# An AdaLN block's kernel: a new order for the first two batches and for the last hidden step, with GpSimd's weight splits placed without pauses

## The diff under test

The first batch has functions of its own (`qk_scale_first`, `exp_first`, `tanh_q_first`, `kv_first`, `y_first`, `Y_first`): k's scale is made before q's, exp and tanh read PSUM, GpSimd makes the numerator times (1 + tanh q), and y is made and transposed in two halves. The gates and rows of the modulation are copied out of PSUM by ScalarE and not by VectorE, and their products stand at other places of TensorE's order. The 24 `keep_clock` matmuls between Q and S are gone. GpSimd's wait for the first batch's T ahead of its splits is gone; chunk 4 goes to GpSimd and chunk 2 to VectorE. In the second batch's turn T, y, X and the second layernorm stand elsewhere. The last hidden step of the last batch is made in halves of 256, its low part by VectorE, and the last output is stored in halves.

```diff
-VECTOR_LO = (0, 1, 4)
+VECTOR_LO = (0, 1, 2)
...
@@ sync: loads of the fill @@
-            chunks(0, 1, 2)
+            chunks(0, 1, 2, 3, 4)
             load_x(at(1))
-            chunks(3, 4, 5)
+            chunks(5)
             sp.dma_start(wgate, wmod_dram[2]).then_inc(wgate_loaded, 16)
-            chunks(6)
-            load_xT(at(0))
-            load_xT(at(1))
-            chunks(7, 8)
+            chunks(6, 7, 8)
             sp.wait_ge(h_done, TPB)
             load_x(at(2))
-            chunks(9, 10, 11, 12, 13)
+            chunks(9, 10, 11)
+            load_xT(at(1))
+            load_xT(at(0))
+            chunks(12, 13)
             sp.wait_ge(h_done, TPB * 2)
             load_x(at(3))
             chunks(14)
             sp.wait_ge(mod_ps, 1)
             load_wrow(1)
-            chunks(15, 16, 17, 18, 19)
+            chunks(15)
             store_rows(0)
-            chunks(20)
+            chunks(16)
             sp.wait_ge(rows_stored[0], 16)
             load_rows1(2)
-            chunks(21)
+            chunks(17)
             store_rows(1)
-            chunks(22)
+            chunks(18, 19)
             sp.wait_ge(rows_stored[1], 16)
             load_rows2(0)
-            chunks(23)
+            chunks(20, 21, 22, 23, 24)
             sp.wait_ge(x1_ready, KD)
             load_xT(at(2))
-            chunks(24)
+            chunks(25)
             sp.wait_ge(h_done, TPB * 3)
             load_rows1(3)
             load_x(at(4))
-            chunks(25)
+            chunks(26)
             sp.wait_ge(h2_done, TPB)
             load_rows2(1)
-            chunks(26)
             sp.wait_ge(h_done, TPB * 4)
             load_rows1(4)
             sp.wait_ge(x1_ready, KD * 2)
...
@@ sync: the last store @@
             store(at(NBATCH - 2))
-            store(at(NBATCH - 1))
+            B = at(NBATCH - 1)
+            for f in range(KD):
+                sp.wait_ge(out_half, f + 1)
+                sp.dma_start(out_dram[B[0], :, f, :], x1T[:, B[2], f, :]).then_inc(out_stored[B[2]], 16)
             for k in range(2):
-                sp.wait_ge(out_stored[k], 16 * (NBATCH // 2))
+                sp.wait_ge(out_stored[k], 16 * (NBATCH // 2 + k))
 
 
         @block.gpsimd
...
@@ gpsimd: new functions @@
+            def qk_scale_first():
+
+                for s, ready in ((1, rk_ready), (0, rqk_ready)):
+                    pool.wait_ge(arg_ready, 2 - s)
+                    inv_sqrt(rqk[:, :, s], qk_arg[:, :, s], TPB, ready)
+
+            def kv_first():
+
+                kv = tok[:, 0, :, 2 * D:3 * D]
+                pool.wait_ge(kvc_ready, 1)
+                pool.tensor_tensor(kv, y_sb[:, 0, :].unsqueeze(1).to_broadcast([P, TPB, D]), kv,
+                                   ALU.add).then_inc(kv_ready, 1)
+                pool.wait_ge(kv_ready, 1)
+                pool.wait_ge(th1_ready, TPB)
+                pool.tensor_tensor(kv, kv, tok[:, 0, :, 0:D], ALU.mult).then_inc(gkv_ready, 1)
 
...
@@ gpsimd: order @@
-            split(2)
+            split(3, 4)
             ln1_scale(1)
             rms_scale(at(0))
-            split(3)
-            qk_scale(0)
-            pool.wait_ge(cum_ps, 1)
-            split(5, 6)
+            split(5)
+            qk_scale_first()
+            split(6, 7)
+            kv_first()
+            ln1_scale(2)
+            split(8)
             rms_scale(at(1))
-            split(7, 8)
             qk_scale(1)
             split(9, 10)
             low(s_step(0, 0), 0)
@@ -470,16 +512,15 @@
             low(s_step(0, 1), 1)
             split(12)
             low(s_step(0, 2), 2)
-            split(13)
+            split(13, 14)
             low(s_step(0, 3), 3)
-            split(14)
-            ln1_scale(2)
             split(15)
             b = 1
+            split(16)
             low(s_step(b, 0), 0)
-            split(16, 17)
+            split(17)
+            ln2_scale(0)
             low(s_step(b, 1), 1)
-            ln2_scale(0)
             split(18)
...
             split(26)
+            low(g_step(0, 3), 3)
             ln2_scale(1)
...
@@ scalar: new functions @@
+            def exp_first():
+
+                se.wait_ge(rk_ready, 1)
+                for t in range(TPB):
+                    se.activation(tok[:, 0, t, D:2 * D], up_ps[t][:, D:2 * D], ACT.Exp,
+                                  scale=rqk[:, t, 1:2]).then_inc(w_ready, 1)
+
+            def tanh_q_first():
+                se.wait_ge(rqk_ready, 1)
+                for t in range(TPB):
+                    se.activation(tok[:, 0, t, 0:D], up_ps[t][:, 0:D], ACT.Tanh,
+                                  scale=rqk[:, t, 0:1]).then_inc(qk_out, 1)
+
+            def kv_first():
+
+                se.wait_ge(qk_out, TPB)
+                for t in range(TPB):
+                    q = tok[:, 0, t, 0:D]
+                    se.activation(q, q, ACT.Copy, bias=1.0).then_inc(th1_ready, 1)
+                se.wait_ge(gate_ps, 1)
+                se.activation(gate_raw[:, :, :].rearrange("p m b -> p (m b)"), gt_ps[1][:, 0:2 * KD * NBATCH],
+                              ACT.Copy, scale=0.5).then_inc(gate_step, 1)
+                se.wait_ge(den_ready, 1)
+                se.activation(y_sb[:, 0, :], home(0)[:, D:2 * D], ACT.Copy).then_inc(kvc_ready, 1)
+
+            def rows_part(r):
+                se.wait_ge(mod_ps, r + 1)
+                se.activation(rows_sb[r][:, 0:D], acc_o[0:NBATCH, 0:D], ACT.Copy, scale=0.5).then_inc(row_step, 1)
+                se.activation(rows_sb[r][:, D:2 * D], acc_o[0:NBATCH, D:2 * D], ACT.Copy, scale=0.5,
+                              bias=1.0).then_inc(row_step, 1)
+
...
@@ scalar: order @@
             hT_hi_part(at(0))
+            rep_part(1)
             h_squares(at(0))
-            split(3, 4, 5)
-            qk_part(at(0), 0, 0)
-            qk_part(at(0), 1, 1)
+            split(5, 6)
+            qk_squares(at(0), 0, 0)
+            split(7)
+            qk_squares(at(0), 1, 1, (1, 0))
+            exp_first()
+            tanh_q_first()
+            ww_hi_part(at(0))
             hT_hi_part(at(1))
-            exp_part(at(0))
+            split(8)
+            kv_first()
             h_squares(at(1))
-            split(6)
-            ww_hi_part(at(0))
+            rows_part(0)
             qk_part(at(1), 0, 0)
-            tanh_q_part(at(0))
-            split(7)
-            qk_part(at(1), 1, 1)
+            qk_squares(at(1), 1, 1)
+            yT_hi_part(at(0))
             v_out_part(at(1), 0, 0)
             v_out_part(at(1), 1, 1)
-            split(8, 9, 10)
-            yT_hi_part(at(0))
+            qk_out_part(at(1), 1, 1)
+            split(9)
+            rows_part(1)
             exp_part(at(1))
-            tanh_q_part(at(1))
-            se.wait_ge(gate_ps, 1)
             tanh_s(0, 0)
-            split(11)
-            high(s_step(0, 0), 0)
+            split(10)
             ww_hi_part(at(1))
             tanh_s(0, 1)
-            split(12)
+            high(s_step(0, 0), 0)
+            split(11)
+            tanh_q_part(at(1))
             high(s_step(0, 1), 1)
-            split(13)
             tanh_s(0, 2)
+            split(12, 13)
...
@@ scalar: the tail @@
             h2T_hi_part(b)
-            for s in range(STEPS):
+            for s in range(LAST):
                 tanh_g(b, s)
                 high(g_step(b, s), s)
+            se.wait_ge(alo_ready, g_step(b, LAST) - 1)
+            for k in range(2):
+                se.wait_ge(gt_last, k + 1)
+                se.activation(act[:, LAST % NACT, half(k)], gt_end[k][:, half(0)], ACT.Tanh,
+                              scale=0.5).then_inc(th_last, 1)
+            for k in range(2):
+                se.wait_ge(a_last, k + 1)
+                se.activation(a_hi[:, LAST, half(k)], act[:, LAST % NACT, half(k)], ACT.Copy).then_inc(ahi_last, 1)
...
@@ vector: new functions @@
+            def qk_args_first():
+
+                ve.wait_ge(ems_ready, 2)
+                for s, f in ((1, 1.0), (0, 4.0)):
+                    ve.wait_ge(sq_done, 2 * TPB - s)
+                    ve.scalar_tensor_tensor(out=qk_arg[:, :, s], in0=qk_sq[:, :, s], scalar=f / D,
+                                            in1=ems[:, 0, :, s], op0=ALU.mult, op1=ALU.add).then_inc(arg_ready, 1)
+
+            def y_first():
+
+                ve.wait_ge(cum_ps, 1)
+                ve.scalar_tensor_tensor(out=den[:, :, :], in0=home(0)[:, 0:D].unsqueeze(1).to_broadcast([P, TPB, D]),
+                                        scalar=EPS_DEN, in1=tok[:, 0, :, D:2 * D],
+                                        op0=ALU.add, op1=ALU.add).then_inc(den_ready, 1)
+                for t in range(TPB):
+                    rec_part(at(0), t)
+                ve.wait_ge(gkv_ready, 1)
+                for t, ready in enumerate((y_half, y_ready)):
+                    ve.wait_ge(rec_done, t + 1)
+                    ve.tensor_tensor(y_sb[:, t, :], den[:, t, :], tok[:, 0, t, 2 * D:3 * D],
```

(232 more changed lines are left out.)

35 lines of the change are left out of this document (12 added, 23 removed).

## The computation

```python
mod = (silu(c) @ wmod).reshape(16, 6, 1, 256)
sa, ca, ga, sb, cb, gb = the six parts of mod
ga, gb = (each kept in sign, its size at least 0.25)
h = layernorm(x) * (1 + ca) + sa
q, k, v = split(rms(h) @ w_qkv.T);  q = rms(q);  k = rms(k);  w = exp(k)
y = sigmoid(q) * cumsum(w * v) / (cumsum(w) + 1e-6)      # along the tokens
u, g = split(y @ w_swiglu.T)                              # hidden size 1024
x = x + ga * (h + (u * silu(g)) @ w_out.T)
h = layernorm(x) * (1 + cb) + sb
x = x + gb * ((silu(h @ w_gate.T) * (h @ w_up.T)) @ w_down.T)
```

## The kernel as it stood

| | before |
|---|---|
| time, median of 3 | 691.45 us |
| time of the profiled execution | 693.24 us |
| its span | 691.4 us |
| TensorE matmuls busy (share of the span) | 669.5 us (97%) |
| VectorE busy | 497.0 us (72%) |
| ScalarE busy | 298.6 us (43%) |
| GpSimd busy | 262.3 us (38%) |
| mean granted clock of TensorE | 0.989 |

### One profiled run, no edit

One profiled execution on the slowest core, in us unless ns is written; L12 is line 12 of the kernel. 1 busy time (PEld: TensorE's weight loads), 2 busy tenths in 40 slices (PEclk: granted clock), 3 DMA queues, 4 the chain that ended last, 5 costly groups with the idle time before them and its releaser, 6 DMA issues.

```text
span 691.4 us, 14603 instructions
## 1 busy us (share of the span) xinstructions
PE 669.5 (97%) x5359; PEld 648.9 (94%) x5359; DVE 497.0 (72%) x948; ACT 298.6 (43%) x671; POOL 262.3 (38%) x225
## 2 busy tenths in 40 slices
PE   8899869999999999999999999999999999999997
PEld 6678769999999999999999999999999999999996
DVE  5688776867778687776778777777877777575452
ACT  5643644435354443535344353535445353533231
POOL 4645654332433333243333334333333433232232
PEclk9999989999999999999999999999999999999999
DMA  8243100011110001101100100100010000000000
GB/s 316 66 143 126 56 31 33 16 32 46 31 46 30 30 15 39 37 30 46 30 30 15 45 31 30 46 30 30 15 46 30 15 30 15 17 17 16 17 16 15
DMA packets 15785, 29.52 MB, mean 43 GB/s; under 512 B 1904, under 2 KB 1904, under 8 KB 15760
## 3 DMA queue, kind: packets, MB, share of 16 engines
q1 hardware_dynamic: 15760, 29.19, 12.7%
HBM read 24.92 MB, written 4.26 MB: 42 GB/s over the span
## 4 chain that ended last, share of the span: by engine, by line
PE 88%; DVE 6%; POOL 2%; issue 1%; ACT 1%; DMA 1%; POOLq 0%; SPq 0%; DVEq 0%; ACTq 0%
PE bank L1141 16%; PE bank L1143 16%; PE bank L1142 16%; PE bank L1166 8%; PE bank L1168 8%; PE bank L1167 8%; PE bank L1220 3%; PE bank L1242 3%; PE bank L1240 3%; PE bank L1241 3%; PE bank L1276 1%; PE bank L1264 1%; POOL w_lo L278 1%; POOL a_lo L406 1%; DVE den L883 1%
## 5 line engine op out<-in xcount | busy, mean ns | idle before, releaser
L406 POOL TENSOR_TENSOR a_lo<-act,a_hi 128x512 fp32r<-128x512 f32 x128 | 172.3, 1346 | 352.0 <-ACT a_hi L533 352.0
L533 ACT ACTIVATE a_hi<-act 128x512 fp32r<-128x512 f32 x128 | 80.8, 632 | 187.1 <-DVE act L771 187.1
L1166 PE MATMUL bank<-a_hi,w_hi 128*128 128x256 f32 x512 | 144.4, 282 | 2.3 <-POOL a_lo L406 1.9
L1141 PE MATMUL bank<-h2T_hi,w_hi 128*128 128x256 f32 x512 | 146.2, 285 | 0.0
L1141 PE MATMUL bank<-yT_hi,w_hi 128*128 128x256 f32 x512 | 143.7, 281 | 0.8 <-issue 0.8
L1143 PE MATMUL bank<-h2T_hi,w_lo 128*128 128x256 f32 x512 | 143.7, 281 | 0.0
L1142 PE MATMUL bank<-h2T_lo,w_hi 128*128 128x256 f32 x512 | 143.6, 280 | 0.0
L1143 PE MATMUL bank<-yT_hi,w_lo 128*128 128x256 f32 x512 | 143.0, 279 | 0.0
L1142 PE MATMUL bank<-yT_lo,w_hi 128*128 128x256 f32 x512 | 143.0, 279 | 0.0
L1168 PE MATMUL bank<-a_hi,w_lo 128*128 128x256 f32 x512 | 143.0, 279 | 0.0
L767 DVE SCALAR_TENSOR_TENSOR act<-act,bank 128x512 f32<-128x512 f32 x128 | 86.8, 678 | 78.0 <-ACT act L528 77.1
(11 more groups left out here) (109 smaller groups left out, 1039.1 us busy)
## 6 DMA issues: line engine op xcount, KB each, us to landing
rows<-mod_rows SPq DMA_DIRECT2D x30, 256.0 KB, 3.0
stage<-weights SPq DMA_DIRECT2D x27, 256.0 KB, 4.6
x_sb<-x SPq DMA_DIRECT2D x16, 256.0 KB, 2.8
base<-xT SPq DMA_DIRECT2D x16, 256.0 KB, 2.6
outT<-x1T SPq DMA_DIRECT2D x16, 256.0 KB, 2.1
x1T<-wmod SPq DMA_DIRECT2D x2, 512.0 KB, 3.6
act<-wmod SPq DMA_DIRECT2D x1, 512.0 KB, 6.8
mod_rows<-h_sb SPq DMA_DIRECT2D x1, 32.0 KB, 4.3
```

The source lines that it names most:

```text
L406: pool.tensor_tensor(a_lo[:, s, :], act[:, s % NACT, :], a_hi[:, s, :].bitcast(F32), ALU.subtract).then_inc(alo_ready, 1)
L533: se.activation(a_hi[:, s, :], act[:, s % NACT, :], ACT.Copy).then_inc(ahi_ready, 1)
L1141: pe.matmul(out, w_hi[:, c:c + P], hi, start=k == 0, stop=False)
L1166: pe.matmul(out, w_hi[:, c:c + P], hi, start=first, stop=False, skip_group_check=True)
```

## On the chip

Run time went down by 2.3%.

The changed kernel takes 675.43 us (median of 4 executions, 674.91 to 675.71), against 691.47 us (4 executions, 690.9 to 692.07) for the kernel before beside it: a ratio of 0.9767, 95% interval 0.975 to 0.9784. It is 16.0 us faster.

The account below looks back on a forecast made before the run. TensorE was taken to bound the kernel nearly everywhere, so only its idle and unread work in fill, turn and tail could be won: 6.5 + 3.5 + 2 = 12 us, giving 679.5 us, range 673.5 to 686.

Parts of the forecast that it names:

- Fill, 6.5 us: First batch's start: earlier first hidden step, near 31 us, and row products moved into TensorE's idle time; 6.5 us less.
- Turn, 3.5 us: Second batch's turn: TensorE's waits for y, yT_lo and base (3.4, 3.1, 2.7 us) partly go; 3.5 us less.
- Tail, 2 us: Last chain: halves, VectorE's low part instead of GpSimd's 1.26 us pass, and an earlier half store; about 2 us less.
- Collisions of GpSimd with VectorE: First batch's chain: GpSimd's splits now run beside VectorE's passes and slow them; counted inside the 6.5 us.
- The way to a slower kernel: First batch's y and chunks behind it come later through collisions and TensorE's falling clock; 693.5 us, chance of slower 0.04.

Follow-up runs that it names:

- the first four experiments: Changed kernel with old turn order (680.84 us), GpSimd's pause back (674.67), old tail (677.52); kernel before with 30 more unread matmuls in the turn's waits (689.68).

## Review

### Why the prediction was right, and where it was off

I had predicted 679.5 us, 12 us less than before, from three terms: 6.5 us in the fill, 3.5 in the second batch's turn, 2 in the tail. Measured are 675.43 us, 16.0 us less. The direction and the three places are right. The term that was mis-sized is the turn's: 3.5 us in the sum, 7.7 by the traces, of which the new order alone is worth 5.4. The fill's sum came near, but by two misses that cancel.

The main cause of the outcome is that TensorE, which is 97% busy in the kernel before, lost idle time and work in the fill and the turn, and with the long idle waits the stretches at the lower clock that stood behind them. In the turn its waits fell from 8.2 to 3.7 us. Shown by putting one part back at a time: with the two row products put back between the first batch's hidden steps the changed kernel takes 680.19 us, 4.8 us more; with the old order of the turn 680.84 us, 5.4 us more; with the old tail 677.52 us, 2.1 us more. That is 12.3 of 16.0 us. The other 3.7 us were not taken apart, and the three need not add up exactly. By the traces some 2 us of them lie in the turn, apart from its order, and about 1 us in the fill, where k first, y in halves, the copies on ScalarE, the loads' new order and the exchange of chunks 2 and 4 were never tried alone.

Step by step:

- **Fill, 6.5 us: close, but in part by luck.** By the traces the second batch's first hidden step starts 7.7 us earlier; some 1.6 of that is the slow clock of the one profiled execution of before, so that about 6 us are left. I had expected the first hidden step near 31 us, 4.6 earlier; it starts at 32.3, 3.25 earlier. I had then let VectorE give back about 2 us behind it; the stretch to the second batch's first hidden step shrank by 4.4 us, so nothing of the kind was seen. These two misses nearly cancel. I had counted the row products at nearly 4 us; putting them back costs 4.8, because the second also fills a wait of 2.2 us ahead of the first hidden step, and behind that wait the next matmuls lose 1.4 us to the clock. And I had put the 6.41 us of unread matmuls first among what stood on the chain. Deleting these and the four behind them, and nothing else, changes nothing (ratio 1.0004, interval 0.9992 to 1.0017): TensorE then idles 5.0 us for y, and the next 24 matmuls take 4.95 instead of 3.04 us. In part they had stood in a wait for y (they ran from 27.1 to 33.5 us, and y was ready at 30.1), and the matmuls behind them ran at full clock.
- **Turn, 3.5 us: the mis-sized term.** I took a part of the three waits of TensorE and nothing else. In the trace the waits fell from 8.2 to 3.7 us, 4.5 us, and the matmuls behind them sped up by 3.0 us. That second part is missing from my sum, though the clock stood in the profile of before: 0.63 and 0.62 of full speed in the two stretches behind these waits, one group of 12 matmuls in 3.57 us instead of 2.33. With unread matmuls in the old waits the kernel before ran those groups in 2.33 and 3.06 us and was 1.3 us faster (interval 0.9 to 3.3) with none of VectorE's work moved. So the clock's share is real, and smaller in the medians than in the profiled execution. The order itself is worth 5.4 us: with it put back the turn is 6.05 us longer by the traces, 3.3 us of that in waits.
- **Tail, 2 us: right.** 2.1 us by the run with the old tail, 2.3 by the traces.
- **Collisions of GpSimd with VectorE: real, inside the sum, and small.** Two passes on the first batch's chain took 1.83 and 1.64 us beside GpSimd's splits, 0.83 and 0.69 in the kernel before. With GpSimd pausing there, the cumulative sum starts 2.24 us earlier, but the first hidden step only 1.05, and the kernel takes 674.67 us, 0.8 less; the intervals overlap. Leaving the pause out is thus no part of the change's gain, and may be a small loss within it.
- **The way to a slower kernel** was that these collisions and a falling clock would outweigh the rest. Both happened: the clock was 0.57 from 24 to 28 us, right behind a wait of 2.3 us for the low part of the cumulative sum's input, and the next six matmuls of 512 columns took 2.5 us by their starts, where the six of the following group took 1.4. They cost less than the 3.3 us by which the first hidden step still came earlier.

The Trainium skill, "TensorE: Matmul & The Clock Gate", Part 1: The HAM clock gate, says that TensorE's clock has two levels, 1.2 and 2.4 GHz, set by how busy it has been lately. The traces agree: in the first 125 us of the traces every window that was read with a granted clock below 0.7 holds a wait of 1.7 to 5.0 us or stands right behind one, and matmuls of 512 columns start 0.43 us apart at the lower level and 0.23 at the higher. The reverse does not hold: behind one wait of 1.9 us the clock was 0.57 in one execution and 1.00 in another.

The Trainium skill, "SBUF — State Buffer", Who interferes with whom, says that a VectorE instruction with two inputs in SBUF contends with a GpSimd instruction that reads SBUF, and one with a single SBUF input does not, outside the modes that use both ports. The traces agree: w*v and its sum, with both inputs in SBUF, doubled beside the splits; a reciprocal of 128x256, with one, took 1.74 us beside a GpSimd pass and 1.75 with GpSimd idle (at 80.93 and 83.93 us in the changed kernel). Whether the small scaling told in the last section runs in one of those modes, no run shows.

### What to carry to other kernels

A wait of a nearly saturated TensorE is worth more than its length, if the granted clock behind it is low: price the matmuls of the next few microseconds at both speeds before summing. The loss is not a fixed one: filling the turn's waits with unread matmuls gave 3.4 us in the one profiled turn, but 1.3 us by the medians of whole executions. Unread matmuls on the longest chain need not be work that can be cut, since deleting 24 of them gained nothing here; either put useful products there, as the row products here, or shorten the wait itself. And a product that is moved out of a busy stretch into a wait can pay twice: the two row products are 3.9 us of work, and putting them back cost 4.8 us.

### What was not expected of the hardware

A tiny operation of VectorE can be held up by GpSimd as the large ones are. In the timeline of after, a scaling of two elements per partition (line 908) took 1.26 us where a split of GpSimd (28.60 to 29.98 us) ran beside it, and it takes 0.16 us elsewhere:

```profile
28.75 1.26 DVE L908 TENSOR_SCALAR ms<-hsq 128x2 f32<-128x2 f32 x1
...
64.28 0.16 DVE L908 TENSOR_SCALAR ms<-hsq 128x2 f32<-128x2 f32 x1
```

It ends about when the split does, and no wait of TensorE is put down to it. In the kernel before without its unread matmuls, one of 64 elements per partition took 1.28 us and ended with a split too; it takes 0.19 in the kernel before as it was. Beside GpSimd's own operations of two elements (17.13 to 18.49 us in the changed kernel) such a scaling took 0.17 us, so not every GpSimd operation does this. How much clock is lost is not the same in each execution of one kernel: 13 executions of the kernel before, beside the first four experiments, had a mean granted clock of 0.989 or 0.992 and took 690.34 to 693.71 us. The three at 0.989 took 692.79 to 693.71; of the ten at 0.992, nine stayed below 692 and one took 692.86.
